# GpSimd waits once for two octets and issues sixteen gathers in a row

**Trace summary.** One profiled execution on the slowest core, in us unless ns is written; L12 is line 12 of the kernel. 1 busy time (PEld: TensorE's weight loads), 2 busy tenths in 40 slices (PEclk: granted clock), 3 DMA queues, 4 the chain that ended last, 5 costly groups with the idle time before them and its releaser, 6 DMA issues. The chain is left out here.

```text
span 10385.2 us, 130931 instructions
## 1 busy us (share of the span) xinstructions
PE 6060.7 (58%) x27369; PEld 4844.7 (47%) x27370; DVE 4055.3 (39%) x9369; ACT 1819.2 (18%) x5328; POOL 5104.6 (49%) x5176
## 2 busy tenths in 40 slices
PE   4667666766675676567456533457854564465446
PEld 3455545644564465456344423345643343343334
DVE  5434444444344444444222523347771232222223
ACT  4222222222122222222323210001220000000000
POOL 1654454455445545645566445530026555555655
PEclk9778778878797788788778865558987787787778
DMA  5333332333233323323322144433312232222222
GB/s 163 107 90 88 98 102 86 98 96 99 83 96 103 95 85 106 104 86 90 93 82 81 29 143 161 149 101 124 115 58 85 83 87 79 82 85 73 85 85 79
DMA packets 427956, 995.68 MB, mean 96 GB/s; under 512 B 125200, under 2 KB 195088, under 8 KB 411408
## 3 DMA queue, kind: packets, MB, share of 16 engines
q0 software_dynamic: 245760, 673.51, 22.5%
q1 hardware_dynamic: 138992, 280.94, 8.2%
q10 hardware_dynamic: 43040, 39.60, 1.1%
HBM read 858.93 MB, written 134.74 MB: 96 GB/s over the span
## 5 line engine op out<-in xcount | busy, mean ns | idle before, releaser
L281 POOL DMA_INDIRECT ring<-node_table,idx x4608 | 4488.2, 974 | 3842.5 <-issue 1547.0
L250 DVE SCALAR_TENSOR_TENSOR S<-iota,block_start,dst_f 128x512 f32<-128x512 f32 x1900 | 1425.6, 750 | 3186.7 <-remote 1815.2
L504 PE MATMUL psAT<-ring,S 128*128 128x256 f32 x7600 | 2006.2, 423 | 1083.1 <-DVE AGG L621 949.4
L504 PEld LDWEIGHTS psAT<-ring,S 128*128 128x128 f32 x7600 | 1586.9, 214 | 1435.5 <-DVE S L250 768.8
L769 PE MATMUL psAT<-ring,S 128*128 128x256 f32 x4560 | 1251.9, 435 | 1033.3 <-DVE AGG L865 697.2
L769 PEld LDWEIGHTS psAT<-ring,S 128*128 128x128 f32 x4560 | 976.5, 220 | 1312.3 <-issue 1064.4
L663 DVE TENSOR_TENSOR ring<-ring,psE 128x256 f32<-128x256 f32 x2560 | 877.1, 418 | 721.1 <-remote 317.2
L573 ACT ACTIVATE ring<-ring 128x256 f32<-128x256 f32 x2560 | 844.5, 409 | 1208.9 <-issue 635.9
L281 POOL DMA_INDIRECT ring<-att_table,idx x512 | 494.9, 967 | 470.4 <-issue 470.4
L328 PE MATMUL psAT<-ring,S 128*128 128x256 f32 x1520 | 422.2, 440 | 297.9 <-DVE AGG L372 116.9
L445 PE MATMUL psE<-we_stk,stk 128*128 128x256 bf16 x2560 | 425.1, 305 | 290.4 <-DVE ring L663 160.0
(11 more groups left out here) (316 smaller groups left out, 5162.9 us busy)
## 6 DMA issues: line engine op xcount, KB each, us to landing
stk<-stack_table SPq DMA_DIRECT2D x320, 256.0 KB
ring<-node_table,idx POOLq DMA_INDIRECT x4608
rows_table<-ring SPq DMA_DIRECT2D x64, 1072.0 KB
ring<-rows_table SPq DMA_DIRECT2D x64, 1072.0 KB, 4.9
node_table<-tab ACTq DMA_DIRECT2D x202, 128.0 KB
stack_table<-stk SPq DMA_DIRECT2D x64, 256.0 KB
ring<-att_table,idx POOLq DMA_INDIRECT x512
tab<-in_x ACTq DMA_DIRECT2D x33, 128.0 KB
```

What stands on the lines that cost most here:

```text
L250: nc.vector.scalar_tensor_tensor(S[:, 4 * g:4 * g + 4, :], iota[:, :].unsqueeze(1).to_broadcast([P, 4, P]), block_start[:, bass.ds(blk, 1) ...
L281: nc.gpsimd.indirect_dma_start(ring[:, q, 0:gw], None, table, bass.IndirectOffsetOnAxis(ap=idx[:, q:q + 1], axis=0)).then_inc(gathered[q], 16)
L504: ins = nc.tensor.matmul(psA[:, 0:D], S[:, u, :], ring[:, U * ob + u, 0:D], start=(u == 0), stop=(u == U - 1))
```

**Timings so far.**

| | us |
|---|---|
| median of 3 runs | 10400.5 |
| lowest, highest | 10360.94, 10404.83 |
| profiled execution: its time, its span | 10386.96, 10385.2 |
| busy TensorE matmuls | 6060.7 (58% of the span) |
| busy VectorE | 4055.3 (39%) |
| busy ScalarE | 1819.2 (18%) |
| busy GpSimd | 5104.6 (49%) |
| of that, gathers of node rows, 4608 of 974 ns | 4488.2 |
| of that, gathers of the pass of maxima, 512 of 967 ns | 494.9 |

**Computes.**

```python
# stage 0: five layers of message passing
for l in range(5):
    h_in = h + vn[batch]
    emsg = relu(h_in[src] + edge_attr @ We[l] + be[l])
    agg = segment_sum(emsg, dst, num_segments=4096)
    t = relu((h_in + agg) @ W1[l] + b1[l]) @ W2[l] + b2[l]
    ...
# stage 1: one weighted sum
agg = segment_sum(x[src] * edge_weight[:, None], dst, num_segments=4096)
...
# stage 2: attention over the edges; amax is the pass of maxima
alpha = leaky_relu(a_src[src] + a_dst[dst], 0.2)
amax = segment_max(alpha, dst, num_segments=n)
...
# stage 3: three graph convolutions
for W, b in ((W1, b1), (W2, b2), (W3, b3)):
    h = segment_sum((h @ W)[src] * norm[:, None], dst, num_segments=n) + b
```

**Modification.**

`gather_octet` waits and counts only for the first octet of each pair (`ob` 0 and 2), and there it waits for the slot and the indices of the second one as well. Then it issues the eight gathers of both octets, sixteen in a row. The first four octets of the program (where `k` is 0 and `i` is the integer 0) still wait one by one. No gather, buffer or other engine's instruction is changed.

```diff
         def gather_octet(pool, k, i, ob, table, gw, behind=0):


-            pool.wait_ge(octet_free, NO * k + OB * i + 1 + ob + behind)
-
-            pool.wait_ge(idx_ready, NO * k + OB * i + ob + 1)
-            pool.sem_inc(idx_seen, 1)
+            if ob % 2 == 0 or k == 0 and isinstance(i, int):
+                more = 0 if k == 0 and isinstance(i, int) else 1
+                pool.wait_ge(octet_free, NO * k + OB * i + 1 + ob + more + behind)
+
+                pool.wait_ge(idx_ready, NO * k + OB * i + ob + 1 + more)
+                pool.sem_inc(idx_seen, 1)
             for q in range(U * ob, U * ob + U):
                 nc.gpsimd.indirect_dma_start(
                     ring[:, q, 0:gw], None, table,
```

**Effect.** Slower: a run takes 4.6% more time than it did.

The changed kernel takes 10871.17 us (median of 10, 10840.67 to 10902.25), the kernel before 10402.46 us beside it (median of 10). The ratio is 1.0456, 95% interval 1.0438 to 1.0474: slower by 4.6%, some 470 us. The profiled execution spans 10865.4 us.

A forecast was written before the change was run, and what follows sets the result against it. The prediction said only that the gathers do not bound the kernel, naming no other bound; it added 32 us in the convolutions and some 8 in the weighted pass to 10400, giving 10440 us, range 10380 to 10560.

The forecast's parts named there:

- the gathers do not bound the kernel: Whole trace: convolution matmuls waited only 21.7 us for gathers, message-pass additions 3.2 us, so rows are there in time.
- the pause between two bursts of units: Convolutions: units come in bursts about 6.94 us apart, from 7873.77, then nothing until 7910.57.
- the later release: First octet of each pair released one octet later: 32 us lost in the convolutions, some 8 in the weighted pass.
- The half microsecond for each burst of three octets: Convolutions: estimated loss per burst when the pair behind lands about at the third unit; 64 bursts, 32 us.
- the two times that it compared, 14.10 and 13.88 us: Convolutions: 14.10 us from an octet's release to its landing, against 13.88 us to the burst's third unit.
- the message passes, with their longer octets, absorb the change: Message passes, like the pass of maxima, have longer octets and should absorb the later release; no loss counted.
- a fourth unit of a burst: Strongest way to clearly slower: convolution bursts go on, each losing 3.14 us, 64 of them 200 us, time 10600 us.
- the waits taken off GpSimd: Waits that the change removes from GpSimd are worth almost nothing, as rows are there before TensorE and VectorE need them.
- the wait of 3.33 us ahead of an octet of a message pass: Message pass: GpSimd already idles 3.33 us for a slot ahead of one octet.

**Why the prediction was wrong: the gathers hold TensorE's signals back.**

The main cause: once GpSimd has issued gathers by index in a row for some microseconds, what waits for TensorE's matmuls waits on, in many cases until just after the run's end, and the change turned runs of eight into runs of sixteen. In the message passes TensorE turns a block of sums, ScalarE copies the turned block, and TensorE multiplies the copy. The copies start 0.04 us after the turn in the median where no gathers run; over the 160 blocks they came 725 us late in all, 231 us before. Those passes lost 326 us of the 480 by which the two profiled executions differ. The longer idle times also go with a lower clock: with as many matmuls TensorE was busy for 108.2 us more, at a mean granted clock of 0.766 against 0.782; how much of that lies on the path was not taken apart. With a pause of 2.60 us between the two octets of a pair, and nothing else changed, the kernel took 9685.75 us instead of 10871.17.

Point by point:

- *That the gathers do not bound the kernel, because nobody waits for their rows.* This is the step that failed. The reading of the rows was right: matmuls of the convolutions waited 21.7 us for gathers, and 53.6 after the change. But a gather costs more than the wait for its rows: issuing it delays an engine that has nothing to do with it. The trace of before showed that already. VectorE stood idle for 1815.2 us ahead of the one-hots with a releaser that the profile could not name ("remote"), though it waits there for TensorE's matmuls alone. In the stretch of a convolution from which the prediction took its rows, the matmuls of a unit (an octet's eight tiles into one block) ended by their records at 7890.86 and their sums were added at 7909.90, 3.9 us after the last issue of a run of 24 gathers.
- *That the pause between two bursts of units is the consumers' own.* It was taken as given, and the later release was fitted into it. It was the gathers' work: with direct copies in place of the gathers a convolution fell from about 865 to about 480 us, and where one addition in ten had come more than 11.66 us after its unit, one in ten now came more than 1.00 us after it. (Some of that fall is GpSimd's own time for a convolution's 512 gathers, 640 us at 1.25 us each, which no longer sets a bound.)
- *That the cost is the later release, about 40 us.* The term is zero within the measurement. With every octet released one octet later, but eight gathers at a time, the kernel took 0.9988 of the time before (0.9965 to 1.0011). The half microsecond for each burst of three octets was also more than its rows gave: the two times that it compared, 14.10 and 13.88 us, differ by 0.22.
- *That the message passes, with their longer octets, absorb the change.* They lost most of all, 326 us. Their slots do have time to spare; their chain from TensorE's turn over ScalarE's copy back to TensorE has none, and TensorE's idle time ahead of the matmuls behind it rose from 191.5 to 692.0 us.
- *That a clear loss would come from a fourth unit of a burst whose rows land late.* The loss came without late rows: in a run of 32 gathers in a convolution, a unit's rows had landed by 8269.73, and the unit started at 8288.74, after the sums of the one before it were added.
- *That the waits taken off GpSimd are worth almost nothing.* They are worth less than that. The wait between two octets was a pause in which TensorE's signals came through. The same pause, put into the kernel before at every second octet, made that kernel faster too (ratio 0.9481, 0.9437 to 0.9526). And the wait of 3.33 us ahead of an octet of a message pass, taken for slack, was itself such a late signal. GpSimd waited there for the first of these matmuls, which frees the slot:

```profile
1294.94 2.59 PE L445 MATMUL psE<-we_stk,stk 128*128 128x256 bf16 x8 [6.22 <-DVE ring L663]
...
1296.54 0.95 POOL L281 DMA_INDIRECT ring<-node_table,idx  x1 [0.30 <-issue]
```

By the records all eight were done at 1297.53, and GpSimd's run of gathers ended at 1297.49; the next gather started at 1300.81.

What stays open: whether TensorE's matmuls themselves run late in a run of gathers or only their signals (the ends of matmuls in the trace are modelled; the semaphore of the turn that by its record ended at 3086.86 was raised at 3101.44), and what in a gather by index it is that they wait for. The 115 us of the convolutions are put down to the longer runs because a late release alone left them where they were (2607 us against 2604) and the pause brought them to 2401; in the first two, which lost 67 us, the copies of turned blocks came 83 us later in all; where the 48 us of the third come from, which turns no blocks, was not shown.

**What to carry to other kernels.**

Before gathers by index are batched, look in the trace at what the other engines do while they are issued: if waits for TensorE end, again and again, just when a run of gathers ends, the length of the run is a cost of its own, and a pause of a few us between groups of gathers may be worth more than the idle time it costs (here 2.60 us between octets, for 6.7% over the kernel before). "Nobody waits for the rows" is not the same as "the gathers cost nothing". A wait whose releaser the profile can't name, on an engine whose partner is long done by the records, deserves a look before anything is built on it.

**What the runs showed of the hardware.**

- Signals of TensorE come late inside a run of gathers by index: 0.04 us from turn to copy where no gathers run, 3.44 us (runs mostly of eight) and 10.38 us (sixteen) in the median where the turn ends 6 to 9 us into a run. Where it ended in a run's first 6 us the copy came on time: 0.04 us, 6 of 6 in the kernel before, 67 of 69 with the pause in the changed kernel, 30 of 38 with the pause in the kernel before. The Trainium skill, in "SBUF — State Buffer", section "Who interferes with whom", says that TensorE and ScalarE never wait on anyone for their SBUF ports. No run here shows a wait for such a port; what waits for TensorE is held up all the same, by what path was not shown.
- Signals of VectorE and ScalarE do not come late inside a run: 0.03 us in the median from VectorE's addition to ScalarE's next step, 0.05 us from ScalarE's copy to TensorE's matmul.
- VectorE's instructions do not lengthen: a one-hot takes 750 ns in the mean before and after, and an addition of the sums 0.42 us inside a run and outside.
- Direct copies issued by GpSimd do not have the effect: at most 0.16 us from a unit's end to its addition for the 48 units that ended 11 us or more into a run of copies.
- A pause that waits for a landing is short: 2.60 us in the median from the end of the eighth issue to the next gather. The Trainium skill, in "DMA: Bandwidth & Descriptors", section "Anatomy of one DMA — SWDGE (gpsimd) path", puts the fixed part of such a DMA at about 2.0 us, most of it the confirmation of the last write. The trace agrees: its 2.60 us also hold the moving of the rows.
